# An audio tower with a routed tree: fewer and wider weight products, scores at fixed addresses, a new order of rows and sorting, filler products

### What does this kernel compute?

```python
def reference(x, ...):
    h = conv1d(x, w_eff)                             # x: [8, 750, 64], 16 taps; h: [8, 735, 64]
    h = h + rnn(layernorm(h))                        # two tanh layers of 256, then a 256 -> 64 layer
    flat = layernorm(h).reshape(-1, 64)
    current = 0                                      # tree of depth 7: 255 nodes
    for _ in range(8):
        score = flat @ w1s[current] + b1s[current]
        nodes.append(current); logits.append(score)
        current = current * 2 + (score > 0) + 1
    for i in range(8):                               # a 64 x 64 matrix of each token's own node
        out += (flat @ w2s[nodes[i]] + b2s[nodes[i]]) * gelu(abs(logits[i]))
    return h + out
```

### What was edited?

The high and low parts of the tree weights are stored apart, and within each group by masked copy: 10 positions for the upper levels (level 1 four times, so that one slice with a step serves each copy), then 6 for each of the four copies. Upper products become one of three nodes (192 columns) in place of three of one, lower products one of six (384 columns) in place of three of two. Path scores use the weights of all four groups (48 columns) at a fixed address, and VectorE picks the tile's group by a 0/1 factor and a sum, in place of ScalarE's copy. Duplicates of level 1 and a copy into `comb` are made in gaps of the recurrence. The third batch's buckets move to GpSimd, and sorting of chunk 0 waits for the buckets only ahead of its second half. Rows of batches 1 and 2 are turned together, in different PSUM banks. Chunk 2 is sorted before the first tile. There are 26 filler products (128 columns, result unused) after the recurrence, 8 ahead of ranking, 16 ahead of spreading the slots.

```diff
-        w1s = [sb(f"w1s_{part}", [P, GROUPS, COPIES, PLACES], F16) for part in ("hi", "lo")]
-        w2_p = sb("w2_p", [P, POSITIONS, 2, CH], F16)
+        w1s = [sb(f"w1s_{part}", [P, COPIES, PLACES, GROUPS], F16) for part in ("hi", "lo")]
+        w2_p = sb("w2_p", [P, 2, GROUPS * G_POSITIONS, CH], F16)
...
-        p_keep = [pairs67] + [pairs45] * (2 * CHUNKS - 1)
+        p_keep = [pairs67, pairs23] + [pairs45] * (2 * CHUNKS - 2)
...
+                        link(low_part(at, PIECE))
+                        both = w2_p[:, :, :, :].rearrange("p a (g n) c -> p a g n c", n=G_POSITIONS)
+                        for part in range(2):
+                            last = v.tensor_copy(both[:, part, :, 1:COPIES, :], both[:, part, :, 0:1, :].broadcast_to(
+                                [P, GROUPS, COPIES - 1, CH]))
...
             def path_ways(s, c):
-                dve.wait_ge(s["path_scores_copied"], c + 1)
+                dve.wait_ge(s["path_scores_done"], c + 1)
+                link(v.tensor_tensor(of_group[:, :, :, :],
+                                     p_sc[:, js.start * n:js.stop * n].rearrange("p (i n g) -> p i n g", n=PLACES, g=GROUPS),
+                                     tile_in[:, js, :].unsqueeze(2).broadcast_to(each), ALU.mult))
+                link(v.tensor_reduce(sc[:, js, :], of_group[:, :, :, :], AX.X, ALU.add))
...
-            choose_bucket(v, link, s, 2, "dve")
...
             output_layer(ends[0], 2)
+            for _ in range(AWAKE[0]):
+                shared(banks[3][:, 0:P], ident_h[:, :], every[:, :], start=True)
             turn_rows(ends[0], 1)
+            turn_rows(ends[0], 2)
             token_scores(ends[0], 1)
-            turn_rows(ends[0], 2)
             token_scores(ends[0], 2)
...
             def upper_products(s, i, group_of):
-                    for place, at in ((M1, group_of[i] + BLOCK_AT[1, 0]), (M2, group_of[i] + BLOCK_AT[2, k // 2]),
-                                      (M3, group_of[i] * 2 + (BLOCK_AT[3, k % 2] + k // 2))):
-                        for xh, wh in ((0, 0), (0, 1), (1, 0)):
-                            last = shared(z[:, place * CH:(place + 1) * CH], x_mask[c][:, k, xh, cols],
-                                          w2_p[:, bass.ds(at, 1), wh, :])
+                    first, step = UPPER_AT[k]
+                    at = bass.ds(group_of[i] * G_POSITIONS + first, 3, step=step)
+                    for xh, wh in ((0, 0), (1, 0), (0, 1)):
+                        last = shared(z[:, M1 * CH:A_PLACES * CH].rearrange("p (n c) -> p n c", c=CH),
+                                      x_mask[c][:, k, xh, cols], w2_p[:, wh, at, :])
...
             def lower_products(s, i, group_of):
-                    four = bass.ds(group_of[i] * 4 + (BLOCK_AT[4, 0] + k), 2, step=BLOCK_AT[4, 1] - BLOCK_AT[4, 0])
-                    for xh, wh in ((0, 0), (0, 1), (1, 0)):
-                        shared(z[:, 0:2, :], x_mask[c][:, k, xh, cols], w2_p[:, four, wh, :])
-                    for d5 in range(2):
-                        five = bass.ds(group_of[i] * 8 + (BLOCK_AT[5, d5] + 2 * k), 2)
-                        for xh, wh in ((0, 0), (0, 1), (1, 0)):
-                            last = shared(z[:, 2 + 2 * d5:4 + 2 * d5, :], x_mask[c][:, k, xh, cols], w2_p[:, five, wh, :])
+                    at = bass.ds(group_of[i] * G_POSITIONS + (UPPER + LOWER * k), LOWER)
+                    for xh, wh in ((0, 0), (1, 0), (0, 1)):
+                        last = shared(z, x_mask[c][:, k, xh, cols], w2_p[:, wh, at, :])
...
             def path_scores(s, run, c, group_of):
-                            last = shared(z, x_mask[c][:, k, xh, cols], w1s[wh][:, bass.ds(group_of[i], 1), k, :].rearrange(
-                                "p a n -> p (a n)"))
+                            last = shared(z, x_mask[c][:, k, xh, cols], w1s[wh][:, k, :, :].rearrange("p n g -> p (n g)"))
...
             def tree(s, run):
+                if run == 0:
+                    stay_awake(AWAKE[1])
                 rank(s, run)
+                if run == 0:
+                    stay_awake(AWAKE[2])
                 spread_slots(s)
...
-                sort(s, run, 0)
+                sort(s, run, 0, parts=(0,))
+                pe.wait_ge(s["buckets_by_pool"] if run == 0 else s["buckets_by_dve"], len(BATCHES))
+                sort(s, run, 0, parts=(1,))
...
-                sort(s, run, 1)
+                sort(s, run, 1, js=range(HALF))
                 spread(s, 0)
+                sort(s, run, 1, js=range(HALF, TILES))
                 spread(s, 1)
+                pe.wait_ge(s["slots_b_ready"], 1)
+                sort(s, run, 2)
                 for i in range(SLOT_TILES):
                     top_products(s, i, group_of)
-                    if i == 0:
-                        sort(s, run, 2)
                     upper_products(s, i, group_of)
```

More of the change, by code:

```diff
@@ L71 @@
 POSITIONS = GROUPS * SUB_PAIRS
+UPPER, LOWER = 10, A_PLACES
+G_POSITIONS = UPPER + COPIES * LOWER
+UPPER_AT = [(2 + k // 2 - k % 2 * 2, 2 + k % 2 * 2) for k in range(COPIES)]
 WHOLE, PIECE = 16, 4
@@ L99 @@
 AWAKE_FIRST = 95
+AWAKE = (26, 8, 16)
 def packed_at(sizes):
@@ L274, in tower @@
         sc = sb("sc", [P, SLOT_TILES, PLACES])
+        of_group = sb("of_group", [P, CHUNK, PLACES, GROUPS])
+        tile_after = sb("tile_after", [P, GROUPS, SLOT_TILES])
+        tile_in = sb("tile_in", [P, SLOT_TILES, GROUPS])
         way_4 = sb("way_4", [P, SLOT_TILES, 2])
@@ L295, in tower @@
         pre = [[banks[2], banks[3]], [banks[4], banks[5]]]
-        p_fc, p_xT = banks[6], banks[0].bitcast(F16)
+        p_fc, p_xT = banks[6], [banks[b].bitcast(F16) for b in (0, 0, 2)]
         p_decide = [banks[7], banks[1], banks[7]]
@@ L345, in full_of, with tree_weights @@
             return h_e[:, l, p % 2, :, :] if s == STEPS - 1 else h_f[l][:, :, :]
+        def tree_weights(at, n, part):
+            level, sib = w2_block(at)
+            at_of = at - BLOCK_AT[level, sib]
+            by_group = w2_p[:, part, :, :].rearrange("p (g n) c -> p g n c", n=G_POSITIONS)
+            below = by_group[:, :, UPPER:, :].rearrange("p g (k e) c -> p g k e c", e=LOWER)
+            full = w2_f[:, at:at + n, :]
+            if level == 5:
+                g, each = at_of // 8, slice(2 + 2 * sib, 4 + 2 * sib)
+                if n == 8:
+                    return (below[:, g, :, each, :].rearrange("p k e c -> p k (e c)"),
+                            full.rearrange("p (k e) c -> p k (e c)", e=2))
+                if n == 16:
+                    return (below[:, g:g + 2, :, each, :].rearrange("p g k e c -> p g k (e c)"),
+                            full.rearrange("p (g k e) c -> p g k (e c)", g=2, e=2))
+                k = at_of % 8 // 2
+                return (below[:, g, k:k + 2, each, :].rearrange("p k e c -> p k (e c)"),
+                        full.rearrange("p (k e) c -> p k (e c)", e=2))
+            if level == 4:
+                return below[:, at_of // 4, :, sib, :], full
+            if level == 3:
+                g = at_of // 2
+                each = slice(UPPER - COPIES + 2 * sib, UPPER - COPIES + 2 * sib + 2)
+                return (by_group[:, g:g + 2, each, :].rearrange("p g e c -> p g (e c)"),
+                        full.rearrange("p (g e) c -> p g (e c)", g=2))
+            if level == 2:
+                return by_group[:, :, UPPER - COPIES - 2 + sib, :], full
+            return by_group[:, :, 0, :], full
         def places_of(batch):
@@ L571, in _ @@
             for part, of in enumerate(w1s):
-                nodes = weight("w1", part)[:, ABOVE:].rearrange("p (g n) -> p g n", g=GROUPS)
+                nodes = weight("w1", part)[:, ABOVE:].rearrange("p (g n) -> p n g", g=GROUPS)
                 for side in range(SIDES):
@@ L575, in _ @@
                     to, node = of[rows], nodes[rows]
[L576 to L579, removed]
+                    pool.tensor_copy(to[:, :, 0:UNMASKED, :], node[:, 0:UNMASKED, :].unsqueeze(1).broadcast_to(
+                        [CH, COPIES, UNMASKED, GROUPS]))
+                    pool.tensor_copy(to[:, :, M1, :], node[:, TOP + 1 + side:TOP + 2 + side, :].broadcast_to(
+                        [CH, COPIES, GROUPS]))
                     first = TOP + 3 + 2 * side
                     for half in range(2):
-                        pool.tensor_copy(to[:, :, half:COPIES:2, M2], node[:, :, first:first + 2])
+                        pool.tensor_copy(to[:, half:COPIES:2, M2, :], node[:, first:first + 2, :])
                     first = TOP + 7 + COPIES * side
-                    pool.tensor_copy(to[:, :, :, M3], node[:, :, first:first + COPIES])
+                    pool.tensor_copy(to[:, :, M3, :], node[:, first:first + COPIES, :])
                     first = TOP + 15 + 2 * COPIES * side
-                    pool.tensor_copy(to[:, :, :, A_PLACES:A_PLACES + 2],
-                                     node[:, :, first:first + 2 * COPIES].rearrange("p g (k a) -> p g k a", a=2))
```

(79 more changed lines are left out.)

48 lines of the change are left out of this document (23 added, 25 removed).

### Where does the old version spend its time?

One profiled execution on the slowest core, in us unless ns is written; L12 is line 12 of the kernel. 1 busy time (PEld: TensorE's weight loads), 2 busy tenths in 40 slices (PEclk: granted clock), 3 DMA queues, 4 the chain that ended last, 5 costly groups with the idle time before them and its releaser, 6 DMA issues.

```text
span 166.5 us, 6673 instructions; the slowest of 8 cores (163.1 to 166.5 us)
## 1 busy us (share of the span) xinstructions
PE 136.8 (82%) x2689; PEld 117.7 (71%) x2689; DVE 96.1 (58%) x294; ACT 46.4 (28%) x175; POOL 55.1 (33%) x170
## 2 busy tenths in 40 slices
PE   6937629949999999952389799999999999999940
PEld 6927618949999999841245589777898877897730
DVE  2497378945878985559696943475115355033360
ACT  3732136635666665520011502010011100000000
POOL 7480249895000000122710003752037350243600
PEclk9996995795999999995558996999857999789997
DMA  3974999960000000000000000000000000000001
GB/s 30 251 213 76 166 234 229 251 135 14 12 4 8 4 4 10 9 11 8 2 4 0 0 0 4 4 0 4 0 4 0 4 0 4 0 6 6 0 6 55
DMA packets 8908, 7.37 MB, mean 44 GB/s; under 512 B 3978, under 2 KB 7466, under 8 KB 8874
## 3 DMA queue, kind: packets, MB, share of 16 engines
q1 hardware_dynamic: 8476, 6.89, 19.2%
q10 hardware_dynamic: 398, 0.01, 0.1%
HBM read 6.59 MB, written 0.20 MB: 41 GB/s over the span
## 4 chain that ended last, share of the span: by engine, by line
PE 72%; DVE 15%; issue 4%; ACT 4%; DMA 1%; POOL 1%; DVEq 0%; POOLq 0%
PE pairs L1244 71%; DVE wc_p L673 2%; DMA ph<-phases_dram 1%; POOL rs L542 1%; DVE x_p L664 1%; ACT keep L1165 1%; DVE h_lo L730 1%; DVE xp L717 1%; ACT L1126 1%; DVE xt L842 1%; ACT h_hi L1150 1%; DVE trig L651 1%; DVE stats L697 1%; DVE total L971 0%; DVE xp L714 0%
## 5 line engine op out<-in xcount | busy, mean ns | idle before, releaser
L1244 PE MATMUL pairs<-h_hi,w_hi 128*128 128x49 f16 x492 | 35.5, 191 | 0.1
L1244 PE MATMUL pairs<-w_p,w_f 128*128 x432 | 30.8, 222 | 0.1
L1244 PEld LDWEIGHTS pairs<-w_p,w_f 128*128 128x128 f16 x432 | 25.8, 104 | 5.0 <-issue 0.2
L1244 PEld LDWEIGHTS pairs<-h_hi,w_hi 128*128 128x128 f16 x492 | 26.8, 100 | 3.2 <-issue 2.5
L1244 PE MATMUL pairs<-h_hi,w_lo 128*128 128x49 f16 x324 | 26.5, 185 | 0.3 <-issue 0.3
L1150 ACT ACTIVATE h_hi<-pairs 128x98 f16<-128x98 f32 x82 | 19.8, 256 | 20.6 <-PE pairs L1244 20.2
L960 DVE TENSOR_TENSOR weighed<-pairs,coef 128x384 f32<-128x384 f32 x18 | 10.0, 556 | 25.8 <-PE pairs L1244 18.9
L1244 PE MATMUL pairs<-h_lo,w_hi 128*128 128x49 f16 x324 | 24.0, 186 | 0.5 <-issue 0.3
L730 DVE TENSOR_TENSOR h_lo<-h_f,h_hi 128x98 f16<-128x98 f32 x52 | 13.8, 265 | 10.7 <-ACT h_f L1152 9.9
L1244 PEld LDWEIGHTS pairs<-h_hi,w_lo 128*128 128x128 f16 x324 | 18.9, 97 | 0.5 <-issue 0.4
L1244 PEld LDWEIGHTS pairs<-h_lo,w_hi 128*128 128x128 f16 x324 | 18.3, 97 | 1.2 <-DVE h_lo L730 0.4
(11 more groups left out here) (214 smaller groups left out, 269.2 us busy)
## 6 DMA issues: line engine op xcount, KB each, us to landing
w_f<-w_dram SPq DMA_DIRECT2D x4, 512.0 KB, 10.3
w_f<-w_dram SPq DMA_DIRECT2D x4, 256.0 KB, 12.1
early<-taps_dram SPq DMA_DIRECT2D x2, 256.0 KB, 5.8
early<-weights_dram SPq DMA_DIRECT2D x1, 512.0 KB, 7.7
w_f<-w_dram SPq DMA_DIRECT2D x4, 128.0 KB, 10.7
early<-weights_dram SPq DMA_DIRECT2D x1, 384.0 KB, 7.1
w2t_f<-w_top_dram SPq DMA_DIRECT2D x2, 192.0 KB, 3.9
w_f<-w_dram SPq DMA_DIRECT2D x6, 64.0 KB, 4.9
```

What stands on the lines that cost most here:

```text
L1244: return mm(z, w, x, start=start, stop=True, skip_group_check=True)
```

### How long did it take before?

| what | before |
|---|---|
| median time | 168.44 us |
| the profiled execution's own time | 168.23 us |
| its span (slowest of 8 cores, 163.1 to 166.5) | 166.5 us |
| busy: PE, PEld, DVE, ACT, POOL | 82%, 71%, 58%, 28%, 33% |
| chain that ended last: PE, DVE, ACT | 72%, 15%, 4% |
| PE granted clock, 72-76, 76-84, 84-88, 88-92 us | 0.92, 0.50, 0.50, 0.87 |
| PE busy, 72-76, 76-80, 80-84 us | 1.33, 1.39, 0.87 us of 4 each |
| PE granted clock, 110-120, 120-130, 130-140, 140-150 us | 0.99, 0.67, 1.00, 0.83 |
| DVE, POOL busy, 100-160 us | 24.0 us, 23.5 us |
| twelve unsorting products at 161.10 us | 0.54 us |
| bucket choice of the third batch on DVE, in the chain | 81.21 to 82.68 us |
| GpSimd's sum of one tile (103.89 to 107.75 us, 148.08 us on) | 3.4 to 3.9 us |
| last path score of a chunk to its first weighed tile (143.6 to 148.0 us) | 4.4 us |

### What did the forecast say?

The prediction took TensorE to bound the stretch from the recurrence's end to the store. Its terms summed as 168.4 - 21 - 5 - 3 + 3 = 142.4 us; it predicted 142.5 us, range 138 to 149.

### Faster or slower?

Change in run time: -18.3%.

The changed kernel takes 137.27 us (median of 4 runs, 136.51 to 137.52) against 168.27 us for the kernel before (4 runs, 167.28 to 168.55): a ratio of 0.8166, 95% interval 0.8116 to 0.8217, or 31.0 us less. The forecast was 142.5 us with a range of 138 to 149, so the direction held and the time fell just under the range. Ratios and their intervals leave out executions in which the cores of one die ran slower at a lower granted clock, as some do whatever the kernel; the medians do not.

The account below looks back on a forecast made before the run.

Parts of the forecast that it names:

- TensorE bounds the stretch behind the recurrence: End of recurrence to store: TensorE sets the time, chain on its products from 93 to 159 us; VectorE, GpSimd below half busy.
- most of the 73 ns per narrow product was not streaming: Tree's weight products in the tiles: 648 take 47.0 us, 72 ns each for 64 or 128 columns, mostly not streaming.
- The reason named beside it: Tree's weight products in the tiles: each has an address from a register, named beside the 72 ns.
- 12 x 0.24 us per tile: New wide node products: 0.08 us for 192 columns, 0.16 us for 384; 2.9 us per tile, 26 us for nine.
- The term itself: Node products in the tiles: cut from 72 to 24 per slot tile, 47.0 us to 26 us, saving 21 us.
- Path scores, 5 us: Path scores in the tiles: 10.5 us falls to 5.3 us at fixed addresses, 45 ns each, saving 5 us.
- The added remark: Path scores in the tiles: they probably also stop pulling the clock down after them; no separate size given.
- Ahead of the tiles, 3 us: Before the tiles: third bucket choice off VectorE's chain, sorting fills the wait for keep, fillers speed sorting; saves 3 us.
- one of the 3 us: Sorting ahead of the tiles: fillers should win back about 1 us of the 6.35 us of slow sorting.
- The 3 us charged against the change: Weight copies in VectorE's recurrence gaps cost 1 us; new tile waits for GpSimd's sum and first weighed tile, 2 us.
- The strongest way to the other side: VectorE's copies and wide duplicates delay recurrence steps; tiles bound by weighing and summing at 7 us each: 170 us; slower 0.03.

### Why was the prediction right in direction and too cautious in size?

The main cause of the 31 us is that TensorE no longer waits for its own address arithmetic. Before, a tile had 72 node products with 38 instructions of register arithmetic among them, which work the addresses out from the tile's group, and a chunk had 39 path scores with 27. With narrow products of 64 and 128 columns put back into the changed kernel it took 163.4 us; with the same narrow products at fixed addresses 136.6 us, as with the wide ones (137.3 us); with narrow products at one register address, worked out once and used again, 138.7 us. So 26 us hang on the arithmetic for the node products. With the old path scores put back alone the kernel took 146.1 us; with scores as narrow but at a fixed address 136.0 us.

The stage itself shows the same. From the first node product to the last, as the median of the eight cores, the kernel before takes 63.5 us and the changed one 36.4; with the narrow products and their arithmetic 62.6, at fixed addresses 37.2, at one register address 37.2, with the old path scores 45.3, and with those at a fixed address 35.9 us.

The two undone parts cost 26 and 9 us, more than 31 in sum, as the narrow products in the new layout need 44 register instructions per tile and the old kernel needed 38: 5.96 us in place of 5.02, 8.5 us over nine tiles.

The halved clock is a smaller part. With the old path scores put back it cost 2.9 of 9.2 us on the slowest core. In the kernel before, the 36 lower products behind the three blocks took 3.50, 3.84 and 3.67 us; at 134 ns their 24 register instructions would take 3.2 us, so the clock cost them some 1.4 us, an estimate from these rows.

Point by point:

- That TensorE bounds the stretch behind the recurrence, and keeps bounding it: right. PE is busy 36.69 of 36.90 us there.
- That most of the 73 ns per narrow product was not streaming: right. The reason named beside it, an address from a register, was half right: 72 products take 3.06 us with such an address and with a fixed one, and the arithmetic that makes the addresses is what cost. The gain was then reckoned from width, 12 x 0.24 us per tile, as if wide products were needed for it. They are one way to have fewer addresses, 16 register instructions per tile in place of 38, which at 134 ns would be 2.1 us and fit behind 2.94 us of streaming. The term itself was 21 us and measured 18.9 us: it was taken from busy time, 47.0 us, which includes the overlap of the last records, while start to start the old products took 45.4 us.
- Path scores, 5 us: too small, 7.9 us measured. I gave the new ones 45 ns each, and they take 25 ns (3.0 us for all, not 5.3). The added remark that they would stop pulling the clock down held: 1.00 in the tiles against 0.89, and at fixed addresses the clock holds at 12 columns too.
- Ahead of the tiles, 3 us: measured 3.9 us (1.7 up to sorting, 2.2 from there to the first node product). TensorE's wait for `keep`, 0.9 us before, is gone, and so is the third bucket choice from the chain, but bucket choice, order of rows and order of sorting were not undone one by one, so what each brings is not shown. Nor is it shown that the fillers bring one of the 3 us: without them the first eighteen sorting products took 0.5 us longer in the trace (medians of the cores), and the time did not change measurably.
- The 3 us charged against the change: this is the step that failed, with the scores. VectorE's strided copies in the gaps of the recurrence were to cost 1 us; the recurrence ended at 72.6 us, before at 72.8, and over the cores at 68.7 to 72.6 against 70.6 to 73.7. Waits for GpSimd's sum and for the first weighed tile of a chunk were to cost 2 us; in the tiles PE waited 0.2 us for a sum, once. A sum of 3.4 us and a delay of 4.4 us in a chunk of 13 us were covered, since TensorE puts a tile back in token order only two tiles later. In the first chunk they were covered only just: that wait of 0.2 us is there.

In sum, on the slowest cores: 18.9 us from the node products, 7.9 from the scores, 3.9 ahead of the tiles, 0.5 from the rest of the tiles, 0.2 from the recurrence and 0.3 at the end make the 31.7 us of span. The forecast had 21, 5 and 3 of these and took 3 off.

With no charge, 168.4 - 21 - 5 - 3 would have been 139.4 us, and with the scores at 25 ns some 137 us. The strongest way to the other side, a recurrence held up by VectorE and tiles bound at 7 us by weighing and summing, did not appear: VectorE was busy 27.7 of 36.9 us in the tiles, and a tile without scores took 3.7 us (120.30 to 124.00 us).

### What carries over to other kernels?

Where many small products (or other instructions) take addresses worked out from a register, count the register instructions ahead of them in the built program (instructions, not the operations packed into them) and compare the count's time, here some 134 ns each, with the streaming; use one address for more columns, let addresses repeat, or compute over all choices at a fixed address and select afterwards, as VectorE does here with two instructions per chunk. A trace shows such a bound as products back to back without a named wait, at distances well above those of the same shape with a fixed address, with records of register arithmetic between their weight loads. A thin stretch costs twice: the products behind it may run at half clock, so take its time and that of what follows.

### What did the hardware show beyond expectation?

- Register arithmetic on TensorE's queue costs 132 to 135 ns per instruction where it bounds the products: 5.02 us over 38 and 5.96 us over 44 in the node products, 3.65 us over 27 in the first block of path scores. It goes by instructions and not by operations: 135, 154 and 61 operations would give 37, 39 and 60 ns. In the trace, where nothing else holds them, neighbouring ones start 113 ns apart behind an instruction of one operation and 123 to 139 ns apart behind one of several. A product with an address from a register costs no more than one with a fixed address (3.06 us for 72 either way).
- A wait ahead of such a stretch hides some of it: the first 36 upper products of the kernel before, behind a wait and a sort, took 1.05 us with 8 register instructions recorded among them, the same 36 in later chunks 1.89 and 1.98 us with 13.
- A product with its own 128-column weight load can follow the last every 29 ns at 64 columns and every 25 ns at 12 or 48; the weight loads cost no time of their own in any of them.
- 39 scores of 12 columns spread over 3.6 us were followed by a granted clock of 0.50 to 0.58, 1.2 GHz for most of that time, in the kernel before; with the old scores put into the changed kernel the same followed 13 of 24 blocks over the eight cores, while on none of the eight cores the clock fell from 91 to 123 us when the scores, at a fixed address, took 1.0 us.
